# Order of SyncE's issues and of ScalarE's casts in the plain node-gather passes of a four-layer graph network

**Profile.** How to read it: one execution, slowest core, us unless ns; L and a number is a source line. 1 busy time by engine, 2 the same in 40 slices (tenths; PEclk the granted TensorE clock), 3 DMA queues, 4 the chain that set the end, 5 groups by cost and what they waited for, 6 DMA issues and landing times. The chain is left out here.

```text
span 6079.3 us, 123535 instructions
## 1 busy us (share of the span) xinstructions
PE 4402.2 (72%) x28821; PEld 3170.3 (52%) x28822; DVE 4283.1 (70%) x7439; ACT 2931.0 (48%) x6167; POOL 3405.8 (56%) x2627
## 2 busy tenths in 40 slices
PE   0258865555555888885888477777777799999994
PEld 0246654444443666653666365666666555555552
DVE  5756644333335999994666477777777899999998
ACT  2446634444432333332665255555556455555552
POOL 2058854444434777762887477777775144444442
PEclk9999976777766898896999699999999899999997
DMA  2433432333332333332433233333333222222221
GB/s 91 169 72 92 92 76 65 80 85 79 86 84 62 82 78 78 82 80 53 93 90 87 53 64 64 65 65 65 64 66 65 58 66 66 66 66 65 65 65 27
DMA packets 384233, 451.95 MB, mean 74 GB/s; under 512 B 154895, under 2 KB 316378, under 8 KB 384065
## 3 DMA queue, kind: packets, MB, share of 16 engines
q1 hardware_dynamic: 308710, 429.80, 25.4%
q0 software_dynamic: 73920, 21.42, 5.4%
q10 hardware_dynamic: 1560, 0.18, 0.0%
HBM read 396.47 MB, written 52.05 MB: 74 GB/s over the span
## 5 line engine op out<-in xcount | busy, mean ns | idle before, releaser
L620 POOL DMA_INDIRECT work<-table,work x990 | 1214.6, 1227 | 1067.3 <-issue 504.1
L1599 PE MATMUL bank<-msplit,work 125*128 125x208 bf16 x8910 | 1092.7, 281 | 437.6 <-DVE wide L988 400.8
L605 POOL DMA_INDIRECT ring<-table,stage x825 | 997.3, 1209 | 320.5 <-issue 318.3
L1599 PEld LDWEIGHTS bank<-msplit,work 125*128 125x128 bf16 x8910 | 861.0, 109 | 507.9 <-DVE wide L988 400.3
L666 ACT ACTIVATE wide<-wide 125x240 f32 (+2 forms) x715 | 318.0, 447 | 1080.5 <-DMA wide<-in_efT 351.9
L642 POOL DMA_INDIRECT wide<-x_table,wide x495 | 610.5, 1233 | 321.3 <-issue 136.6
L1370 DVE TENSOR_TENSOR_SCAN work<-work,carry,bank 128x375 f32<-128x375 f32 x600 | 563.6, 981 | 249.2 <-issue 236.3
L662 POOL TENSOR_TENSOR work<-work 125x768 f32<-125x768 f32 x200 | 364.5, 1822 | 579.5 <-ACT work L874 579.5
L988 DVE TENSOR_TENSOR wide<-bank,work 125x416 f32<-125x416 f32 (+1 forms) x825 | 438.0, 541 | 179.4 <-PE bank L1599 177.6
L1748 PE MATMUL bank<-work 125*125 125x512 f32 x1200 | 549.6, 594 | 0.0
L1609 PE MATMUL bank<-wide 125*128 x2700 | 388.7, 200 | 213.4 <-issue 193.5
(11 more groups left out here) (251 smaller groups left out, 8217.0 us busy)
## 6 DMA issues: line engine op xcount, KB each, us to landing
wide<-S_dram SPq DMA_DIRECT2D x240, 480.0 KB, 3.4
work<-pen_dram SPq DMA_DIRECT2D x300, 187.5 KB
work<-key_dram SPq DMA_DIRECT2D x165, 281.2 KB
work<-in_dst_flat SPq DMA_DIRECT2D x200, 183.1 KB
work<-ef_parts SPq DMA_DIRECT2D x500, 72.5 KB
S_dram<-work SPq DMA_DIRECT2D x60, 480.0 KB, 2.5
wide<-rel_dram SPq DMA_DIRECT2D x55, 468.8 KB
ef_parts<-wide SPq DMA_DIRECT2D x330, 58.6 KB
```

Source lines behind the costliest of these rows:

```text
L605: pool.indirect_dma_start(out=ring[:, k, 0:width], out_offset=None, in_=source, in_offset=bass.IndirectOffsetOnAxis(ap=stage[:, k:k + 1].b ...
L620: pool.indirect_dma_start(out=tring[par][:, NT + k, :], out_offset=None, in_=source, in_offset=bass.IndirectOffsetOnAxis(ap=tstage[par][:, ...
L1599: ins = mm(bank[:, j % 4, c * 256:c * 256 + UW], oh[par][:, m, (2 * j + c) * P:(2 * j + c) * P + 128], parts[:, q, m, :, :].rearrange("p f ...
```

**Old kernel.**

- time, median of 3 (lowest to highest): 6095.37 us (6093.9 to 6096.09)
- the profiled execution: 6081.09 us, span 6079.3 us
- busy PE / DVE / ACT / POOL: 72% / 70% / 48% / 56%
- mean DMA rate: 74 GB/s
- one-hot passes of ScalarE, L697 and L701, two each a turn: 1221 and 1226 ns each
- VectorE mask multiplication L988 / reduction L993: 541 / 532 ns
- ScalarE waiting for the feature load (L666), whole span: 351.9 us
- load of the destination one-hots, 480.0 KB, issue to landing: 3.4 us
- key row, broadcast: 281.2 KB
- six stores to `ef_parts` a turn: 58.6 KB each

**Reference program.**

```python
x = _layernorm(x + _L0_gnn_ref(x, edge_index, W1, b1, W2, b2))      # two GCN convolutions
x = _layernorm(x + _L1_gnn_ref(x, edge_attr_16, ..., src, dst, edge_type_90))
x = _layernorm(x + _L2_gnn_ref(x, edge_index, edge_weight, ...))
x = _layernorm(x + _L3_gnn_ref(x, edge_attr_16, ..., src, dst))

def gcn_conv(x, row, col, W, b, num_nodes):
    ...
    msg = norm[:, None] * h[row]
    out = jax.ops.segment_sum(msg, col, num_segments=num_nodes)
    return out + b
```

**Patch.** On SyncE the feature load of a piece is issued ahead of the key row and the stores, up to one turn earlier than before relative to them, with a wait of its own for the subtraction that last reads the buffer (before, the stores' wait covered it). The stores follow the key row, and the load of the destination one-hots comes last and for one block earlier than it was at the same place, that is one turn later for the same block; this holds in all three plain passes. On ScalarE the first feature cast of a turn stands behind the source one-hots and the last cast of the piece before.

```diff
                 def features_in(i, par):
                     if p == "l0b":
+                        if not (isinstance(i, int) and i < 2):
+                            sp.wait_ge(f_s1, i - 1)
                         settle(sp)
                         sp.dma_start(f_x[par], ef_flat[:, ds(i * PIECE, PIECE)]).then_inc(f_in[par], 16)
...
                 dst_onehots(0, 0)
-                dst_onehots(1, 1)
                 features_in(0, 0)
                 features_in(1, 1)
                 for it in range(5):
                     key(it)
+                features_in(2, 0)
+                features_out(0, 0)
                 with sp.Fori(0, (TURNS - 5) // 2) as it:
                     for j in range(2):
-                        features_out(it * 2 + j, j)
-                        features_in(it * 2 + (j + 2), j)
-                        key(it * 2 + (j + 5))
-                        dst_onehots(it * 2 + (j + 2), j)
-                for b in range(TURNS - 3, BLOCKS):
-                    if b < TURNS + 2:
-                        features_out(b - 2, b % 2)
-                    if b < TURNS:
-                        features_in(b, b % 2)
-                    dst_onehots(b, b % 2)
+                        if p == "l0b":
+                            features_in(it * 2 + (j + 3), 1 - j)
+                            key(it * 2 + (j + 5))
+                            features_out(it * 2 + (j + 1), 1 - j)
+                        else:
+                            key(it * 2 + (j + 5))
+                        dst_onehots(it * 2 + (j + 1), 1 - j)
+                for b in range(TURNS - 3, BLOCKS + 1):
+                    if b + 1 < TURNS:
+                        features_in(b + 1, (b + 1) % 2)
+                    if b <= TURNS:
+                        features_out(b - 1, (b - 1) % 2)
+                    dst_onehots(b - 1, (b - 1) % 2)
...
                 def turn(it, par, half, stage=True):
-                    feature_part(it, par, 0, f_in[par], half * 16 + 16, f_x, f_c0, half)
                     if stage:
                         source_onehots(it + 2, par)
                     if not (isinstance(it, int) and it == 0):
                         feature_part(it - 1, 1 - par, 2, f_s2, it, f_rest, f_c2)
+                    feature_part(it, par, 0, f_in[par], half * 16 + 16, f_x, f_c0, half)
                     act.wait_ge(t_dma[par], half * (16 * ND) + landed(n, par, 0))
```

**Predicted.** The prediction took GpSimd's six gathers, 9.1 us a turn, as the floor and expected second-pass turns of about 11.7 us, 4.0 us saved in each of 52: 6095 - 208 + 8 = 5895 us, range 5805 to 5985.

**After the run.** The kernel now needs 4.0% less time.

The changed kernel takes 5848.16 us (median of 4, 5847.16 to 5854.25) beside 6094.64 us before: a ratio of 0.9598, 95% interval 0.9581 to 0.9614, 246 us less. The profiled execution took 5847.16 us, with a span of 5845.3 us. The profiled execution of the kernel before took 6081.09 us, 14 us less than its timed median, so the two profiles lie 234 us apart and the timed medians 246 us. Where those 12 us lie no trace shows.

What follows compares the result with a forecast made beforehand.

Steps and rivals of the forecast that it cites:

- The wait is the load's, and goes with it, 6.5 us a turn: Second plain pass: ScalarE's wait for the feature load, about 6.5 us of a 15.66 us turn, goes when issued a turn earlier.
- Moving the cast behind the one-hots only costs, 1.8 us of lost overlap: Second pass: VectorE's work no longer runs beside the four one-hot passes, adding about 1.8 us, a turn of 10.7 us.
- The one-hots behind the stores cost up to 1 us a turn: Second pass: destination one-hots issued behind six stores delay PE's first sum, up to 1 us more, a turn about 11.7 us.
- The feared case: One-hots delay PE as long as ScalarE waited; second pass gains nothing, 110 other turns lose 0.5 us: 6150 us; slower 0.04.
- The floor is GpSimd's gathers at 9.1 us: Second pass: six GpSimd gathers at 1.21 + 0.30 us bound a turn at 9.1 us, already the first pass's pace.
- The first and third passes lose 8 us: First and third passes: one-hot load behind the key row costs 0 to 0.2 us a turn, about 8 us in all.

**Why the forecast held, and which of its steps did not.**

The forecast was 5895 us, in a range of 5805 to 5985; measured were 5848 us. It summed a second pass whose turn falls from 15.7 to 11.7 us. The turn fell to 11.14 us, and all that the span lost (234.0 us) lies between the start of that pass and the start of the next.

**The main cause.** Before each first cast of the edge features ScalarE stood idle for 6.7 us of a 15.7 us turn, and VectorE and PE with it (kernel before, 1050 to 1450 us, 25 turns; us in total, times, longest):

```profile
ACT wide L666 <- DMA wide<-in_efT: 166.7, 25, 7.1
...
PE bank L1599 <- DVE wide L988: 156.5, 36, 6.3
DVE wide L1016 <- ACT wide L666: 156.0, 25, 6.6
```

That cast had to wait for two transfers that SyncE issued one behind the other: six stores of the piece two before (which free the buffer that the cast writes), and the feature load (which brings what it reads). With both dependencies taken away (the loads left out, the stores taken from another buffer) and every order left as before, the kernel took 5833 us in one run beside 6078 us on the same chip: 245 us, what the change itself saved (246 us). In the changed kernel the cast waits for no transfer in the stretch read. So the change gains by taking these two waits off the path, and by nothing else of its size.

**"The wait is the load's, and goes with it, 6.5 us a turn": wrong.** The profile named the load, because it landed last. Leaving the feature load out altogether saved 55 us, 1.1 us a turn; the cast then waited 5.5 us a turn, for the stores:

```profile
ACT wide L663 <- DMA ef_parts<-wide: 149.1, 27, 6.1
```

(waits of that kernel, 1050 to 1450 us: 149.1 us over 27 turns.) SyncE's new order, with nothing moved on ScalarE, left 2.9 us of waiting for the stores, a turn of 12.64 us, 157 us saved. Two waits stood side by side, and each hid most of the other. Both together are worth 4.8 us a turn, not 6.5 us: with both gone the turn took 10.87 us.

**"Moving the cast behind the one-hots only costs, 1.8 us of lost overlap": wrong in sign.** It puts 4.9 us of one-hot passes between the stores' issue and the cast that needs them landed, and between the load and the cast. Alone, with SyncE's order as before, it saved 133 us. On top of SyncE's new order it took the turn from 12.64 to 11.14 us. The lost overlap did not lengthen the turn: with the new order, the cast ahead of the one-hots and no wait for the stores, a turn took 11.33 us, no less than with the cast behind them. VectorE had its input earlier there and waited 4.6 us a turn for PE's look-ups instead; in the changed kernel it waits 4.4 us for the cast and 0.6 us for PE.

**"The one-hots behind the stores cost up to 1 us a turn": right in kind, about half the size at most.** PE waits for them 0.4 us a turn in the changed kernel. Put ahead of the stores they make the turn 10.60 us in place of 11.14 us in the profiled executions, which are of two chips. Over the whole kernel the two can't be told apart (ratios 0.9578, 0.9565 to 0.9591, and 0.9598, 0.9581 to 0.9614). The feared case, PE waiting for them as long as ScalarE had for its transfers, did not come. With SyncE's new order alone PE did wait for them 2.9 us a turn.

**"The floor is GpSimd's gathers at 9.1 us": a true floor, but another came first.** With neither wait left a turn took 10.87 us. With each store cut from 125 rows to 8, the same number of issues and the same work on the engines, it took 9.21 us, and GpSimd waited for next to nothing but its own issue (one execution of each kernel). So the stores' traffic costs 1.66 us a turn even where nothing waits for a store. It shows as gaps ahead of PE's sums (3.0 us a turn for the weight loads, 1.7 us with small stores; 2.0 and 0.6 us for the matmuls) and as VectorE's waits for PE (3.4 and 1.8 us). What fills those gaps on PE the profile does not show, and no run here told it.

The stores write 480 bytes from each of 125 rows. The Trainium skill, page "DMA: Bandwidth & Descriptors", section Specifications, says that transfers under 512 bytes miss the line rate, since the DMA engine then reads, modifies and writes. No run here had longer rows, so whether these stores are dear for that reason stays open; what is shown is that 58.6 KB stores cost the turn 1.66 us more than 3.8 KB ones.

The time of an issue is not the time of the transfer. The Trainium skill, page "Perfetto Trace Analysis", section "Per-instruction lifecycle: what the profiler-reported window actually captures", says that for a DMA instruction the whole data movement lies outside the window that is reported. This trace agrees: in the kernel without feature loads the six issues took 3.80 us from 1202.74 us on, and the cast that waited for their landing ran at 1211.20 us, 4.7 us after the last issue.

**"The first and third passes lose 8 us": not borne out, they lose nothing between them.** Their gathers took 3.7 and 5.2 us less from first to last than before. The first pass gave this back at its ends, so that the second began 3.7 us later; from the third pass's first gather on the span was 3.8 us shorter. PE did wait for the later one-hots (18.1 us in 31 waits between 450 and 800 us), but the gathers, which set the pace there, did not get slower by it.

**The sum.** 4.0 us were expected of 52 turns (208 us). In the profiles 4.56 us came of 54 (246 us), and 12 us went back at the two ends of the pass, which leaves the 234 us. The later start, 6.6 us, comes with the cast's place: the first subtraction is 27.5 us behind the first gather with the cast moved alone, and 18.3 us with SyncE's order alone, against 19.2 us before. The later end, 5.8 us, comes with SyncE's order: the next pass begins 79.8 us behind the last subtraction with it alone, and 73.5 us with the cast moved alone, against 72.5 us before.

The forecast's addition has a slip besides: 15.66 us less 6.5 us, plus 1.8 us, is 11.0 us and not 10.7 us, and with the one-hots 12.0 us and not 11.7 us. By its own terms it would have said 3.7 us saved in each of 52 turns, 192 us, further from the 246 us measured. That the number came out near is to this extent luck. It rests on two errors that met: a wait of 6.5 us taken for the load's alone, and a cost charged for the move that in truth took away the rest of it.

**What to carry to other kernels.**

A wait in a profile bears the name of the dependency that ended last; before you price its removal, list every semaphore that the instruction waits for and ask when each would have been satisfied. Where an instruction reads a buffer that one transfer fills and writes a buffer that another one empties, the second can hold it nearly as long as the first: here 5.5 of 6.7 us. Placing the instruction later in its engine's own order was then worth nearly as much as the new order of the transfers (133 and 157 us). Leaving out one transfer, then cutting the dependency on the other too, tells the two apart in two runs.

**What the runs showed of the hardware that was not expected.**

Traffic that nothing waits for still had a price: six stores of 58.6 KB a turn made it 10.87 us instead of 9.21 us with stores of 3.8 KB, at a mean DMA share of only 0.46 against 0.38:

```profile
1050.00:1450.00 400.00, 300.72 (x2540) 238.12 (x2538) 235.96 (x553) 248.59 (x407) 269.15 (x222) 0.90 0.46 110
```
```profile
1150.00:1550.00 400.00, 341.33 (x3016) 273.29 (x3016) 273.01 (x653) 295.23 (x482) 320.40 (x262) 0.93 0.38 94
```

(Window; PE, PEld, DVE, ACT, POOL busy in us with instructions; granted clock; DMA share; GB/s. The first is the kernel with full stores, the second the one with small stores, neither with a wait before the first cast.)

The granted clock was 0.90 and 0.93 in these two, and a look-up matmul took 276 and 268 ns on average. At 54 of them a turn that is 0.4 us of PE's time, so the clock can hold only a part of the 1.66 us.

The granted clock in the second pass was 0.72 in the stretch from 1050 to 1450 us before, with PE idle for VectorE some 6 us in each turn, and 0.83 after the change, and a look-up matmul took 290 ns on average in place of 311 ns. PE was busy for 226 and 301 us of the 400 us. Busy time alone does not set the clock: the kernel with neither wait had 0.90 with the same 301 us. In the traces before and after, a set of twelve takes mostly either 2.26 us or 1.24 us, the two levels of the clock (1.2 and 2.4 GHz).
